# A fused attention and mixture-of-experts block: value products of eight heads, a ring of sixteen network products, sums kept in the input tile, and new orders on every engine

## What was changed

- `pv` takes eight heads (two groups of four) per step; the ring of exponentials grows from 8 to 12 heads.
- `hidden_u` and `hidden` (12 and 10 slots) become one ring of 16; GpSimd weighs a slot in place, and a slot comes free with its `down` product.
- `partial` and `result` are gone: the step `y` adds the network's sum into `xin`, `wo` adds the output projection into `xin`, in either order, and the store reads `xin`.
- The two `wo` products of an entry go into one bank and are added by one VectorE instruction.
- The order lists of all five engines are new.

```diff
@@ -69,10 +69,10 @@
 HPAD = 32
 QUAD = 4
-QUADS = H // QUAD
 HCOLS = HD + 1
 SHARE = 2
-PACKS = QUADS // SHARE
+OCT = SHARE * QUAD
+PACKS = H // OCT
 PASSES = ((0, 0), (0, 1), (1, 0))
@@ -93,86 +93,86 @@
...
 PE_ORDER = """
...
-xnT.0 warm.0 vg.0 rope.0.0 rope.0.1 up.0 up.1 warm.1 warm.2 warm.3 xnT.1 up.2 vg.1 up.3 rope.1.0 rope.1.1 up.4
...
-main.3.6 down.23 max.3.1 outT.1 down.24 main.3.7 up.34 wo.0.0 down.25 pv.3.0 pv.3.1 main.3.8 main.3.9 up.35
-up.36 wo.1.1 main.3.10 main.3.11 down.26 out.2 down.27 main.3.12 main.3.13 down.28 down.29 up.37 wo.1.0
-main.3.14 main.3.15 up.38 pv.3.2 pv.3.3 outT.2 up.39 down.30 wo.2.1 down.31 out.3 down.32 wo.2.0 down.33 down.34
-down.35 outT.3 down.36 down.37 down.38 down.39 wo.3.1 wo.3.0
+warm.0 warm.1 warm.2 warm.3 xnT.0 vg.0 rope.0.0 rope.0.1 up.0 up.1 xnT.1 vg.1 gates_b.0.3 gates_b.0.0 rope.1.0
...
+main.3.5 up.36 max.3.1 down.26 main.3.6 down.27 down.28 main.3.7 up.37 down.29 main.3.8 main.3.9 pv.3.0
+main.3.10 main.3.11 out.2 down.30 outT.1 down.31 main.3.12 main.3.13 up.38 wo.1 main.3.14 main.3.15 down.32
+up.39 down.33 pv.3.1 outT.2 down.34 out.3 wo.2 down.35 down.36 outT.3 down.37 down.38 down.39 wo.3
...
 SP_ORDER = """
-store_parts.0 load_rows.0 store_parts.1 send_shift.0.0.1 load_rows.1 store_parts.2 send_shift.0.1.1 load_rows.2
-send_shift.1.0.1 load_gates.1 send_shift.1.1.1 store_parts.3 load_rows.3 send_shift.2.0.1 send_shift.2.1.1
-load_gates.2 send_shift.3.0.1 send_shift.3.1.1 load_gates.3 store_out.0 store_out.1 store_out.2 store_out.3
+store_parts.0 load_rows.0 store_parts.1 send_shift.0.0.1 load_rows.1 load_gates.1 send_shift.0.1.1 store_parts.2
+load_rows.2 send_shift.1.0.1 send_shift.1.1.1 store_parts.3 load_rows.3 send_shift.2.0.1 load_gates.2
+send_shift.2.1.1 send_shift.3.0.1 store_out.0 load_gates.3 send_shift.3.1.1 store_out.1 store_out.2 store_out.3
 """
...
@@ -309,10 +309,7 @@
         tanh = sb("tanh", [P, 2, S])
         act = sb("act", [P, 2, S])
-        hidden_u = sb("hidden_u", [P, HU, S])
-        hidden = sb("hidden", [P, CHUNKS, S])
-        partial = sb("partial", [P, 2, T, D])
-        result = sb("result", [P, T, D])
+        hidden = sb("hidden", [P, RING, S])
         v_bank = [bank(f"v_bank{i}") for i in range(2)]
         a_bank = [bank(f"a_bank{i}") for i in range(2)]
@@ -512,21 +509,21 @@
                                         ident).then_inc(v_filled, 1)
                 elif name == "pv":
-                    b, q = index
-                    pe.wait_ge(a_free, A_INDEX["main", b, QUAD * q + QUAD - 1] + 1)
-                    if b == 0 and q == 0:
+                    b, pack = index
+                    pe.wait_ge(a_free, A_INDEX["main", b, OCT * pack + OCT - 1] + 1)
+                    if b == 0 and pack == 0:
                         pe.wait_ge(pv_cleared, 1)
                         pe.wait_ge(value_ones_set, 2 * SHARE)
-                    pack, e = divmod(q, SHARE)
-                    if e == 0 and PACKS * b + pack > 0:
+                    if PACKS * b + pack > 0:
                         pe.wait_ge(heads_t_done, PACKS * b + pack)
-                    for t in range(T):
-                        for g in range(QUAD):
-                            s = QUAD * q + g
-                            last = mm(pv_bank[HPAD * g:HPAD * g + SHARE * HCOLS, pack * S:(pack + 1) * S],
-                                      values[:, b, t, s, :], probs[:, s % PB, t, :],
-                                      start=(t == 0 and e == 0), stop=(t == T - 1 and e == SHARE - 1))
+                    for e in range(SHARE):
+                        for t in range(T):
+                            for g in range(QUAD):
+                                s = OCT * pack + QUAD * e + g
+                                last = mm(pv_bank[HPAD * g:HPAD * g + SHARE * HCOLS, pack * S:(pack + 1) * S],
+                                          values[:, b, t, s, :], probs[:, (H * b + s) % PB, t, :],
+                                          start=(t == 0 and e == 0), stop=(t == T - 1 and e == SHARE - 1))
                     last.then_inc(pv_done, 1)
                 elif name == "out":
@@ -547,12 +544,14 @@
                         last = nc.tensor.transpose(dst[:, t * P:(t + 1) * P], heads[:, t, :], ident)
                     last.then_inc(a_filled, 1)
                 elif name == "wo":
-                    b, t = index
+                    (b,) = index
                     pe.wait_ge(a_free, A_INDEX["outT", b] + 1)
                     if b == 0:
                         pe.wait_ge(wout_loaded, 16)
-                    mm(v_fill("wo", b, t)[:, 0:D], out_t[:, t * P:(t + 1) * P], wo,
-                       start=True, stop=True).then_inc(v_filled, 1)
+                    dst = v_fill("wo", b)
+                    for t in range(T):
+                        last = mm(dst[:, t * D:(t + 1) * D], out_t[:, t * P:(t + 1) * P], wo, start=True, stop=True)
+                    last.then_inc(v_filled, 1)
                 elif name == "up":
                     (n,) = index
@@ -575,10 +574,10 @@
                         pe.wait_ge(wout_loaded, 16)
                     if ch == 0 and b > 0:
-                        pe.wait_ge(partial_done, b)
+                        pe.wait_ge(y_added, b)
                     pe.wait_ge(hidden_done, n + 1)
                     for t in range(T):
-                        last = mm(y_bank[:, t * D:(t + 1) * D], hidden[:, ch, t * P:(t + 1) * P], wd[:, ch, :],
+                        last = mm(y_bank[:, t * D:(t + 1) * D], hidden[:, n % RING, t * P:(t + 1) * P], wd[:, ch, :],
                                   start=(ch == 0 and t == 0), stop=(ch == CHUNKS - 1), skip_group_check=True)
                     last.then_inc(down_done, 1)
@@ -689,14 +688,15 @@
                     b, s = index
                     src = filled("main", b, s)
-                    if QUADS * b + s // QUAD - 1 > 0:
-
-                        act_e.wait_ge(pv_done, QUADS * b + s // QUAD - 1)
-                    act_fn(probs[:, s % PB, :, :], src[:, :].rearrange("p (t s) -> p t s", t=T), ACT.Exp,
+                    n = H * b + s
+                    if n >= PB:
+
+                        act_e.wait_ge(pv_done, (n - PB) // OCT + 1)
+                    act_fn(probs[:, n % PB, :, :], src[:, :].rearrange("p (t s) -> p t s", t=T), ACT.Exp,
                            scale=SCALE).then_inc(a_free, 1)
                 elif name == "heads_t":
                     b, pack = index
-                    act_e.wait_ge(pv_done, QUADS * b + SHARE * (pack + 1))
+                    act_e.wait_ge(pv_done, PACKS * b + pack + 1)
                     if b > 0 and pack == 0:
                         act_e.wait_ge(v_filled, V_INDEX["out", b - 1] + 1)
@@ -805,6 +805,7 @@
                 v.memset(by_quad[:, :, e, :, other:other + HCOLS], 0.0).then_inc(value_ones_set, 1)
                 v.memset(by_quad[:, :, e, :, e * HCOLS + HD:(e + 1) * HCOLS], 1.0).then_inc(value_ones_set, 1)
             v.memset(pv_bank[:, :], 0.0).then_inc(pv_cleared, 1)
+            added = [[] for _ in range(B)]
             for name, *index in steps_of_dve():
                 if name == "norm":
                     norm(*index)
@@ -853,19 +854,19 @@
                 elif name == "hidden_u":
                     (n,) = index
                     dve.wait_ge(act_done, n + 1)
-                    if n >= HU:
-                        dve.wait_ge(hidden_done, n - HU + 1)
-                    v.tensor_tensor(hidden_u[:, n % HU, :], act[:, n % 2, :], gu_bank[n % 2][:, S:2 * S],
+                    if n >= RING:
+                        dve.wait_ge(down_done, n - RING + 1)
+                    v.tensor_tensor(hidden[:, n % RING, :], act[:, n % 2, :], gu_bank[n % 2][:, S:2 * S],
                                     ALU.mult).then_inc(hidden_u_done, 1)
-                elif name == "partial":
+                elif name == "y":
                     (b,) = index
                     dve.wait_ge(down_done, CHUNKS * (b + 1))
-                    if b > 1:
-                        dve.wait_ge(v_free, after_v("wo", b - 2, T))
-                    v.tensor_tensor(partial[:, b % 2, :, :],
-                                    y_bank[:, 0:T * D].rearrange("p (t d) -> p t d", t=T),
-                                    xin[:, b, :, :], ALU.add).then_inc(partial_done, 1)
+                    if "wo" in added[b]:
+                        dve.wait_ge(v_free, V_INDEX["wo", b] + 1)
+                    added[b].append("y")
+                    total = xin[:, b, :, :].rearrange("p t d -> p (t d)")
+                    v.tensor_tensor(total, y_bank[:, 0:T * D], total, ALU.add).then_inc(y_added, 1)
                 elif name == "out":
                     (b,) = index
@@ -883,14 +884,13 @@
                                                ALU.mult)
                     last.then_inc(v_free, 1)
                 elif name == "wo":
-                    b, t = index
-                    src = filled("wo", b, t)
```

(110 more changed lines are left out.)

## What the kernel has to compute

```python
xn = layernorm(x)                                  # x: 32 x 256 tokens x 128, float32
q, k, v = (einsum('bsh,oh->bso', xn, w) for w in (wq, wk, wv))   # 16 heads of 8
q, k = rope(q), rope(k)
attn = softmax(q @ k.T / sqrt(8)) @ v              # per batch entry and head, 256 x 256
attn = einsum('bso,ho->bsh', attn, wo)
gates = softmax(xn @ Wg.T); scores, inds = top_k(gates, 2); scores /= sum(scores)
y = sum over the 2 chosen of 16 experts of  scores * (silu(xn @ We_gate.T) * (xn @ We_up.T)) @ We_down.T
shared = silu(xn @ Ws_gate.T) * (xn @ Ws_up.T) @ Ws_down.T
y = y + sigmoid(xn @ Wsg.T) * shared
return x + attn + y
```

## The kernel as it stood

| | before |
|---|---|
| time, median of 3 (range) | 136.7 us (136.09 to 137.45) |
| profiled execution | 136.92 us |
| its span, slowest core | 135.1 us |
| spans of cores 0, 2, 4, 7 (granted clock) | 134.7, 135.1, 133.5, 134.5 us (0.985 to 0.987) |
| spans of cores 1, 3, 5, 6 (granted clock) | 131.1, 130.3, 131.1, 130.9 us (0.997 to 1.000) |
| TensorE, VectorE, ScalarE, GpSimd busy | 119.2, 101.8, 78.6, 57.0 us |
| TensorE busy, 20 to 40 and 40 to 60 us | 17.77 and 20.00 us |
| VectorE busy, 20 to 40 and 40 to 60 us | 18.66 and 19.41 us |
| DMA issues of `gates_b`: size, issue to landing | 576 KB, 7.8 us |

### Its profile

The page is one execution under the profiler, slowest core; times in us unless marked ns, Lnnn a source line. Parts: engine busy times, 40 slices in busy tenths (PEclk is TensorE's granted clock), DMA queues, the critical chain, the costliest instruction groups (busy, mean ns, idle before and its releaser), DMA issues.

```text
span 135.1 us, 3325 instructions; the slowest of 8 cores (130.3 to 135.1 us)
## 1 busy us (share of the span) xinstructions
PE 119.2 (88%) x1142; PEld 100.8 (75%) x1142; DVE 101.8 (75%) x281; ACT 78.6 (58%) x196; POOL 57.0 (42%) x73
## 2 busy tenths in 40 slices
PE   0099998959999999998999999999999999569891
PEld 0089887759999979675969969977969969455891
DVE  5567998979999999997999989985867633053152
ACT  7549884558454837866836945776839547521310
POOL 7940581837949774023298000000069300088040
PEclk9999999999999999999999999999999999977999
DMA  4899242700043642829345300006900007800011
GB/s 78 205 267 315 90 116 54 184 5 5 0 116 83 153 132 56 175 59 240 63 118 143 97 2 10 2 2 158 196 2 0 11 2 199 187 4 21 22 39 39
DMA packets 7217, 12.34 MB, mean 91 GB/s; under 512 B 1131, under 2 KB 5409, under 8 KB 6433
## 3 DMA queue, kind: packets, MB, share of 16 engines
q1 hardware_dynamic: 6864, 12.05, 35.0%
q10 hardware_dynamic: 337, 0.09, 0.3%
HBM read 9.91 MB, written 2.15 MB: 89 GB/s over the span
## 4 chain that ended last, share of the span: by engine, by line
PE 63%; DMA 14%; DVE 12%; issue 4%; SPq 2%; ACT 2%; POOL 1%; DVEq 0%
PE gu_bank L423 15%; PE v_bank L502 10%; PE y_bank L581 10%; PE a_bank L492 9%; DMA out<-result 9%; PE pv_bank L527 8%; PE v_bank L423 3%; DMA rows<-shift 2%; DMA xin<-x 2%; SPq L990 2%; PE a_bank L461 2%; DVE hidden_u L858 2%; DVE act L850 1%; DVE stats L739 1%; PE y_bank L432 1%
## 5 line engine op out<-in xcount | busy, mean ns | idle before, releaser
L937 POOL TENSOR_TENSOR hidden<-hidden_u,gates_b 128x256 f32<-128x256 f32 x40 | 28.2, 730 | 47.4 <-DMA gates_b<-gates_dram 42.3
L836 DVE TENSOR_REDUCE neg_max<-v_bank 128x2 f32<-128x512 f32 x64 | 42.1, 683 | 6.7 <-PE v_bank L502 6.2
L695 ACT ACTIVATE probs<-a_bank 128x512 f32<-128x512 f32 x64 | 36.4, 595 | 17.3 <-PE a_bank L492 15.4
L423 PE MATMUL gu_bank<-xnT_high,weights_high 128*128 128x256 f32 x80 | 25.7, 321 | 1.8 <-DVE hidden_u L858 1.8
L502 PE MATMUL v_bank<-rows 123*128 123x256 bf16 x128 | 23.6, 273 | 0.0
L492 PE MATMUL a_bank<-rows 125*128 125x256 bf16 x128 | 23.0, 277 | 0.6 <-DMA rows<-shift 0.6
L581 PE MATMUL y_bank<-const,hidden 128*128 128x128 f32 x160 | 23.2, 274 | 0.0
L423 PE MATMUL gu_bank<-xnT_low,weights_high 128*128 128x256 f32 x80 | 22.8, 286 | 0.0
L423 PE MATMUL gu_bank<-xnT_high,weights_low 128*128 128x256 f32 x80 | 22.8, 284 | 0.0
L850 DVE SCALAR_TENSOR_TENSOR act<-tanh,gu_bank 128x256 f32<-128x256 f32 x40 | 16.2, 411 | 8.4 <-ACT tanh L716 8.1
L716 ACT ACTIVATE tanh<-gu_bank 128x256 f32<-128x256 f32 x40 | 15.3, 385 | 11.1 <-PE gu_bank L423 10.8
(11 more groups left out here) (86 smaller groups left out, 168.8 us busy)
## 6 DMA issues: line engine op xcount, KB each, us to landing
gates_b<-gates_dram SPq DMA_DIRECT2D x6, 576.0 KB, 7.8
...
```

Of the source, the lines that this page charges most:

```text
L423: last = mm(dst, w[i], x_parts[j], start=(n == 0), stop=(n == len(PASSES) - 1))
L695: act_fn(probs[:, s % PB, :, :], src[:, :].rearrange("p (t s) -> p t s", t=T), ACT.Exp, scale=SCALE).then_inc(a_free, 1)
L836: v.tensor_reduce(neg_max[:, half, at, :], src[:, :].rearrange("p (t k) -> p t k", t=T), AX_X, ALU.max, negate=True).then_inc(v_free, 1)
L937: g.tensor_tensor(hidden[:, ch, :], hidden_u[:, n % HU, :], gates_b[b % DEPTH][:, min(ch, PAIRS), :], ALU.mult).then_inc(hidden_done, 1)
```

## Timing with the edit

New time over old: 0.979, so faster.

| | before | after |
|---|---|---|
| time, median of 10 | 136.84 us | 134.61 us |
| ratio, 95% interval | | 0.979 (0.973 to 0.985) |
| profiled execution, its span | 136.92, 135.1 us | 132.22, 130.4 us |
| TensorE, VectorE busy | 119.2, 101.8 us | 118.5, 101.3 us |

What follows compares the result with a forecast made beforehand. TensorE on the slowest core, running dry twice near its end, was taken to bound the kernel. Span 135.1 - 4.8 (store) - 1.0 (start) + 0.5 (new waits) = 129.8 us; 1.8 us over the span gives 131.6 us, range 129.3 to 134.2.

Steps and rivals of the forecast that it cites:

- this wait and its place: Near the slowest core's end, VectorE waits for a store of 8.60 us behind the last gates broadcast; TensorE idles 2.8 us.
- the store's term: Near the slowest core's end: 2.8 + 0.5 us of idleness and 1.5 us of low clock removed, together 4.8 us.
- this floor of 131 us: Cores of the same run with clock 1.000 are some 131 us long, where the slowest core would land.
- The step that failed: Value products stay as many; the ring of sixteen and new orders cost plus 0.5 us of new small waits.
- The start: All warming products move into the idle 6.6 us ahead of the first transpose; counted as 1 us gained.
- The stated danger: Last shift's second half, behind the last gates broadcast, takes 8.6 us; idleness and low clock return, 138.5 us; slower 0.05.

## Afterwards

### Why the prediction was right about the cause and too large in the sum

**The main cause.** The kernel became faster because no sum waits any longer behind a gates broadcast for the store of the batch before it. In the kernel before, VectorE could not add a projection into the single result tile until the last store had landed; that store lay behind the two DMAs of a gates broadcast, 576 KB each, on the sync queue and took 8.60 us, TensorE ran dry for 2.84 us, and its granted clock then fell to 0.70 over 5 us. With the sums written to the input tile and nothing else changed, the kernel took 132.83 us against 136.44 us, with every core at full clock: 3.6 us, no less than the 2.9 us of the whole change. The prediction named this wait and its place, and that step held.

The Trainium skill, "DMA: Bandwidth & Descriptors", section "Queues, rings and completion order", states that a DMA engine takes the descriptors of one ring in ring order. The traces agree: the store issued 0.6 us behind the broadcast took 8.60 us, and the median store of that kernel 2.7 us.

**The whole.** Forecast were 131.6 us, 5.1 us less than before, and a range up to 134.2 us. The median of all ten times, 134.61 us, is above that range; the ratio of 0.979, about 133.9 us, is inside it and gives little more than half of the forecast gain. That the time fell into the range is in part luck, as one term was too large and another had the wrong cause.

**The size of the store's term.** Predicted 2.8 + 0.5 + 1.5 = 4.8 us for the idle time and the low clock of the slowest core; measured 3.6 us. The time is that of the slowest core. Four cores of the profiled execution kept their clock and ended at 130.3 to 131.1 us, so the slowest of them stood only 4.0 us below the slowest of all; and in other executions fewer cores were hit (the kernel before took from 135.5 to 137.5 us). The prediction read this floor of 131 us from the table and then subtracted a larger number.

**The step that failed.** The prediction said that the value products stay as many, and counted the ring of sixteen and the new orders at plus 0.5 us. The count of products was the wrong thing to look at. A step of eight heads starts only when all eight exponentials (0.6 us each) are done, and it then takes 1.85 us. With all of the change's code on the old orders the kernel took 135.47 us; with only the value products taken back to four heads at their old places it took 132.90 us. So that part costs 2.6 us there. Between 40 and 126 us TensorE stood idle for 2.2 to 2.4 us on each of the eight cores with steps of eight, and for 0.0 to 0.4 us with steps of four. The wait for exponentials itself is 1.3 us of this, and 0.8 us are waits for VectorE behind the first of these steps, at 59 to 60 us; how the longer hold of TensorE leads to the rest was not traced.

The new orders earn part of it back at another place. Between 20 and 40 us TensorE is busy for 18.5 to 19.9 us on the eight cores of the changed kernel, and for 17.8 us with the old orders. Between 40 and 126 us they are no better: TensorE stands idle there for 1.4 to 3.5 us. Between 78 and 92 us it is busy for 11.34 of 14 us on the slowest core of the changed kernel (11.3 to 13.3 us on the eight cores), and for all 14.00 us on every core of the kernel with the sums alone:

```profile
78.00:92.00 14.00, 11.34 (x115) 9.19 (x113) 11.20 (x32) 8.64 (x21) 4.75 (x7) 1.00 0.51 105
```

```profile
78.00:92.00 14.00, 14.00 (x156) 10.96 (x155) 11.47 (x31) 7.76 (x20) 0.00 (x0) 1.00 0.08 22
```

The largest of these gaps, 1.55 us, is a wait for a shift that the new sync order issues between four row loads and a gates broadcast. The longest shift between 70 and 100 us took 4.7 to 6.1 us to land on the eight cores. With the sums alone it took 2.0 to 2.7 us, although a shift is issued 0.6 us ahead of a broadcast there too, but with no loads right ahead of it. So the broadcast behind is not enough to delay a shift; that the loads ahead do it by themselves was not run.

The books: 136.8 - 3.6 (store wait) + 2.6 (products of eight) - about 1.9 (new orders with the earlier warming; the remainder, not measured by itself) = about 133.9 us, which is 0.979 of 136.84 us.

**The start.** The prediction counted 1 us for warming TensorE before its first work. On the old orders with the sums in place the move brought 2.1 us (130.7 against 132.8 us, two executions). Within the new orders, putting the products back cost nothing (133.28 us, beside 132.96 to 133.78 us). The new orders lose the start's gain again later; where exactly was not isolated. In four executions of the changed kernel, of 133.46 to 133.78 us, the slowest core is one of 131.6 to 132.0 us, and in three of these its mean clock is 0.974, twice the loss of the usual 0.987. Those executions have no trace. A trace of the changed kernel with only the old store wait put back shows where a core can lose the clock again: one core idled 2.7 us for row loads and 2.3 us for a shift, its clock then stood at 0.62 over 4 us and at 0.74 over 4 us, and it ended at 138.3 us, the others at 127.7 to 130.7 us. That the changed kernel's long cores have the same cause is likely but not shown.

**The stated danger.** The prediction feared that the last shift, issued behind the last broadcast, would be as late as the old store. It was not: the broadcast is issued at 101.90 us and the shift at 110.19 us, and the wait it causes leaves TensorE idle for 0.44 us. The danger came one broadcast earlier, in the 1.55 us above, for a shift between row loads and a broadcast.

**The redundancy.** With the old dependence on the store put back into the changed kernel, it took 132.47 and 133.67 us in two executions, no loss, and in two others 138.65 and 140.12 us, with one long core each, whose trace in the second shows no wait for a store. The first store is now issued ahead of the broadcast. So in the changed kernel the place of the store suffices, and in the kernel before the free tile did; the new place of the store alone, in the kernel before, was not run.
